# Value products of a whole batch in one block, one step later

## The edit

The value products of batch j move from step j to step j+1, all four chunks in one block, behind `scores_for_exp(now, 0)` and `output_rows`. The tiles of exponentials become eight and the value tiles three, so that they outlive the step. The copy to `avs` moves a step later, behind the second exponential. `context_back` comes after the third block of scores, and `context_turned` after the fourth. On VectorE the reciprocal moves behind the third reduction, and `cn` behind the top values.

```diff
--- before.py
+++ after.py
@@ -152,13 +152,13 @@
 
         qs = [sb(f"qs{i}", [KC, H * PW], BF16) for i in range(NB)]
         ks = [sb(f"ks{i}", [KC, H * PW], BF16) for i in range(NB)]
-        va = [sb(f"va{i}", [P, H, VW]) for i in range(2)]
+        va = [sb(f"va{i}", [P, H, VW]) for i in range(3)]
         mxt = [sb(f"mxt{i}", [P, H]) for i in range(2)]
         nrem = sb("nrem", [P, H])
         nparts_pad = sb("nparts_pad", [P, P], BF16)
         nparts = nparts_pad[:, 0:3 * H].rearrange("p (t h) -> p t h", t=3)
         nT = [sb(f"nT{i}", [KC, S], BF16) for i in range(4)]
-        pr = [sb(f"pr{i}", [P, HC * S]) for i in range(4)]
+        pr = [sb(f"pr{i}", [P, HC * S]) for i in range(2 * NC)]
         avs = sb("avs", [P, NC // 2 * S])
         rden = sb("rden", [P, H])
         cn = sb("cn", [P, D])
@@ -579,10 +579,10 @@
                 if not live(b):
                     return
                 pool.wait_ge(s["v_out"], b.group() + 1)
-                need(pool, s["av"], b.times(4, -4))
-                if b.base < 2:
-                    pool.wait_ge(s["zeroed"], 9)
-                pool.tensor_copy(va[b.base % 2][:, :, 0:DH],
+                need(pool, s["av"], b.times(4, -8))
+                if b.base < 3:
+                    pool.wait_ge(s["zeroed"], 11)
+                pool.tensor_copy(va[b.base % 3][:, :, 0:DH],
                                  v_all[:, bass.ds(b.times(1), 1), :].rearrange("p o (h d) -> p (o h) d", d=DH)
                                  ).then_inc(s["va_in"], 1)
 
@@ -740,8 +740,8 @@
                 if not live(b):
                     return
                 act.wait_ge(s["s2"], b.times(4, c + 1))
-                need(act, s["av"], b.times(4, c - 3))
-                act.activation(pr[c][:], bank[2 + c % 2][:], ACT.Exp, scale=SCALE).then_inc(s["ex"], 1)
+                need(act, s["av"], b.times(4, c - 7))
+                act.activation(pr[b.base % 2 * NC + c][:], bank[2 + c % 2][:], ACT.Exp, scale=SCALE).then_inc(s["ex"], 1)
 
             def maxima_out(b):
                 if not live(b):
@@ -820,15 +820,15 @@
                 if u == 2 and g is not None:
                     x_turned(g)
                 exps(j, 1)
+                weighted_out(j + (-1))
                 keep_residual(j + (-2))
                 exps(j, 2)
                 if u == 0 and g is not None:
                     ctx_turned(g)
-                context_out(j + (-1))
                 exps(j, 3)
                 if u == 2 and g is not None:
                     second_k(g)
-                weighted_out(j)
+                context_out(j + (-1))
                 if u == 3 and g is not None:
                     second_q(g)
                 normed_out(j + (-2))
@@ -957,7 +957,7 @@
             for t in va:
                 clear(t)
             rest_q(second)
-            dve.wait_ge(s["zeroed"], 7)
+            dve.wait_ge(s["zeroed"], 8)
             for t in va:
                 dve.memset(t[:, :, DH:DH + 1], 1.0).then_inc(s["zeroed"], 1)
 
@@ -1102,18 +1102,18 @@
                 residual_statistics(second)
                 maxes(ahead, 1)
                 residual_moments(second)
-                sums(last)
                 if u == 0 and g is not None:
                     norm(g)
-                normal_context(last)
                 if u == 1 and g is not None:
                     rest_k(g)
                 maxes(ahead, 2)
+                sums(last)
                 if u == 3 and g is not None:
                     rest_q(g)
                 if u == 2 and g is not None and g.base < NG - 1:
                     statistics(g + 1)
                 top_values(third)
+                normal_context(last)
                 normed(second)
                 if u == 3 and g is not None and g.base < NG - 1:
                     moments(g + 1)
@@ -1298,12 +1298,12 @@
                 if c == 0:
                     pe.wait_ge(s["va_in"], b.times(1, 1))
                     need(pe, s["av_out"], b.times(1))
-                wide = va[b.base % 2][:].rearrange("p h w -> p (h w)")
+                wide = va[b.base % 3][:].rearrange("p h w -> p (h w)")
                 to = c // 2 * S
                 for h, head in enumerate(heads_of(c)):
                     at = VW * head - HW * (c % 2)
                     mm = pe.matmul(bank[4][VW * h:VW * (h + 1), to:to + S], wide[:, at:at + VW],
-                                   pr[c][:, h * S:(h + 1) * S], start=c % 2 == 0, stop=c % 2 == 1,
+                                   pr[b.base % 2 * NC + c][:, h * S:(h + 1) * S], start=c % 2 == 0, stop=c % 2 == 1,
                                    tile_position=(0, VW * h), skip_group_check=True)
                 mm.then_inc(s["av"], 1)
 
@@ -1363,22 +1363,23 @@
                 ahead, now, last, second, third = j + 2, j, j + (-1), j + (-2), j + (-3)
                 if live(ahead):
                     scores_for_max(ahead, 0)
+                if live(now):
+                    scores_for_exp(now, 0)
                 if live(second):
                     output_rows(second)
+                if live(last):
+                    for c in range(NC):
+                        times_v(last, c)
+                if u == 0 and g is not None:
+                    turn_ctx(g)
                 if live(ahead):
                     scores_for_max(ahead, 1)
-                if live(now):
-                    scores_for_exp(now, 0)
-                if u == 0 and g is not None:
-                    turn_ctx(g)
                 if live(now):
                     scores_for_exp(now, 1)
                 if u == 1 and g is not None:
                     project_k(g, (1,))
                 if live(j + 1):
                     maxima_turned(j + 1)
-                if live(last):
-                    context_back(last)
                 if u == 2 and g is not None:
                     turn_x(g)
                 if live(ahead):
@@ -1387,17 +1388,16 @@
                     logits(third)
                 if live(now):
                     scores_for_exp(now, 2)
+                if live(last):
+                    context_back(last)
                 if u == 2 and g is not None:
                     project_q(g, (0,))
+                if live(ahead):
+                    scores_for_max(ahead, 3)
                 if live(now):
-                    times_v(now, 0)
-                    times_v(now, 1)
+                    scores_for_exp(now, 3)
                 if live(last):
                     context_turned(last)
-                if live(now):
-                    scores_for_exp(now, 3)
-                if live(ahead):
-                    scores_for_max(ahead, 3)
                 if q is not None:
                     count_group(q, j)
                 if live(second):
@@ -1408,9 +1408,6 @@
                     project_q(g, (1,))
                 if u == 1 and g is not None:
                     project_v(g)
-                if live(now):
-                    times_v(now, 2)
-                    times_v(now, 3)
 
             steps(step)
```

## The computation

```python
x = x + _L0_xattn_ref(_layernorm(x, axis=-1), ctx_1024, ctx_1024, L0_xattn_Wq, ...)
x = x + _L0_ffn_ref(_layernorm(x, axis=-1), L0_ffn_w_g, L0_ffn_c_fc, L0_ffn_c_proj)
...
# in _L0_xattn_ref, of heads Qh, Kh, Vh:
scores = jnp.einsum('bhqd,bhkd->bhqk', Qh, Kh) / jnp.sqrt(jnp.float32(Dh))
attn = jax.nn.softmax(scores, axis=-1)
ctx = jnp.einsum('bhqk,bhkd->bhqd', attn, Vh)
out = ctx.transpose(0, 2, 1, 3).reshape(B, S, D)
return out @ Wo + bo
```

## Where the time went without the edit

| what | value |
|---|---|
| three runs, median | 481.38 us (478.58 to 481.82) |
| profiled execution, its own time | 478.88 us |
| its span in the trace | 477.1 us |
| TensorE busy in the span | 369.1 us (77%) |
| VectorE / ScalarE / GpSimd busy | 295.6 / 247.3 / 252.8 us |
| from 60 to 210 us: reductions of row maxima (four per step) | 90 |
| from 60 to 210 us: `rden` reciprocal, `cn`, `xs` on VectorE, mean of one | 238, 290, 385 ns |

### Profiler output for the unedited kernel

One profiled execution on the slowest core, in us unless ns is written; L12 is line 12 of the kernel. 1 busy time (PEld: TensorE's weight loads), 2 busy tenths in 40 slices (PEclk: granted clock), 3 DMA queues, 4 the chain that ended last, 5 costly groups with the idle time before them and its releaser, 6 DMA issues. The chain is left out here.

```text
span 477.1 us, 12698 instructions
## 1 busy us (share of the span) xinstructions
PE 369.1 (77%) x4281; PEld 321.0 (67%) x4281; DVE 295.6 (62%) x888; ACT 247.3 (52%) x652; POOL 252.8 (53%) x426
## 2 busy tenths in 40 slices
PE   2453799999999998989988920099999999999700
PEld 1332577787877776777766610099999999999700
DVE  6741778888879788787856320054555564655547
ACT  2112066776677677666646521045565555655344
POOL 3826323241676767676547677415555565555610
PEclk9999999999999999999979755579999999999965
DMA  5979969998773959758720101233424333341168
GB/s 147 355 203 191 283 215 292 268 258 182 153 163 110 214 124 189 157 100 197 159 78 30 38 28 34 64 105 101 136 74 121 102 88 107 95 122 47 33 256 273
DMA packets 80262, 70.29 MB, mean 147 GB/s; under 512 B 6365, under 2 KB 68071, under 8 KB 80208
## 3 DMA queue, kind: packets, MB, share of 16 engines
q1 hardware_dynamic: 75600, 61.20, 51.9%
q0 software_dynamic: 4608, 8.40, 5.6%
HBM read 31.50 MB, written 39.26 MB: 148 GB/s over the span
## 5 line engine op out<-in xcount | busy, mean ns | idle before, releaser
L688 POOL DMA_INDIRECT result_d<-rows x80 | 77.7, 971 | 71.6 <-ACT rows L870 43.9
L972 DVE TENSOR_REDUCE mxt<-bank 128x4 f32<-128x512 f32 x128 | 87.1, 683 | 24.3 <-PE bank L1278 23.1
L744 ACT ACTIVATE pr<-bank 128x512 f32<-128x512 f32 x128 | 76.2, 597 | 34.2 <-PE bank L1293 33.8
L1456 PE MATMUL bank<-w,v_all 128*128 128x128 f32 x640 | 77.7, 275 | 0.0
L1456 PEld LDWEIGHTS bank<-w,v_all 128*128 128x128 f32 x640 | 74.7, 192 | 0.0
L646 POOL DMA_INDIRECT slots_d<-stage,slotig x64 | 64.7, 1011 | 17.9 <-issue 17.9
L1292 PE MATMUL bank<-qs,ks 96*128 96x128 bf16 x512 | 70.7, 224 | 1.1 <-issue 1.1
L1293 PE MATMUL bank<-nT,pick 96*128 96x128 bf16 x512 | 70.5, 223 | 0.0
L1166 DVE SCALAR_TENSOR_TENSOR v_all<-bank,v_all 128x512 f32<-128x512 f32 x80 | 54.6, 690 | 21.8 <-ACT v_all L862 20.8
L862 ACT ACTIVATE v_all<-bank 128x512 f32<-128x512 f32 x80 | 47.8, 597 | 17.2 <-PE bank L1422 12.9
L1292 PEld LDWEIGHTS bank<-qs,ks 96*128 96x128 bf16 x512 | 55.0, 108 | 0.2 <-ACT pr L744 0.2
(11 more groups left out here) (150 smaller groups left out, 741.4 us busy)
## 6 DMA issues: line engine op xcount, KB each, us to landing
slots_d<-empty SPq DMA_DIRECT2D x40, 264.0 KB, 6.8
qs<-q_stack_d SPq DMA_DIRECT2D x16, 384.0 KB, 6.1
ks<-k_stack_d SPq DMA_DIRECT2D x16, 384.0 KB, 7.6
rows<-slots_d SPq DMA_DIRECT2D x40, 132.0 KB, 2.8
result_d<-zeros SPq DMA_DIRECT2D x8, 512.0 KB, 8.3
k_stack_d<-kp SPq DMA_DIRECT2D x8, 384.0 KB
q_stack_d<-qp SPq DMA_DIRECT2D x8, 384.0 KB
w<-in_L_ffn_c_fc SPq DMA_DIRECT2D x9, 256.0 KB
```

Of the source, the lines that this page charges most:

```text
L688: pool.indirect_dma_start(result_d, bass.IndirectOffsetOnAxis(ap=br[v % (2 * NCH)][:, t, D:D + 1].bitcast(I32), axis=0), ys[v % NCH][:, t, ...
L744: act.activation(pr[c][:], bank[2 + c % 2][:], ACT.Exp, scale=SCALE).then_inc(s["ex"], 1)
L972: dve.tensor_reduce(mxt[b.base % 2][:, HC * c:HC * c + HC], bank[c % 2][:].rearrange("p (h k) -> p h k", h=HC), AX.X, ALU.max).then_inc(s[ ...
L1456: mm = pe.matmul(bank[6 + i][:, t * D:(t + 1) * D], sq[i][:, f * CH + t * P:f * CH + (t + 1) * P], w2[w][:, f * D:(f + 1) * D], start=f == ...
```

## A guess before measuring

TensorE was taken to set the pace, busy 28.39 us of 30. Gaining 0.4 less 0.3 us a step, 3 us in 32 steps, less 1 at the ends, plus 2 for gaps, gave 481.4 minus 4, 477.4 us; range 467 to 488.

## Measured

Change in run time: +2.3%.

The changed kernel takes 487.06 us (median of 4 runs, 484.65 to 489.89) against 479.98 us for the kernel before (median of 4): 7 us slower by these medians, or 1.5%. The ratio on record is 1.0232, with a 95% interval of 1.0189 to 1.0275. It isn't the quotient of the two medians; it is near the 1.022 that 487.06 us gives against 476.51 us, the median of the 18 runs of the kernel before that were made beside the experiments, and by it the loss is 11 us. The time lies in the range, on the other side of the forecast.

What follows compares the result with a forecast made beforehand.

Steps and rivals of the forecast that it cites:

- The strongest rival: Follow-ups' rival on TensorE: one 1 us block of value products holds back scores for ScalarE and VectorE; about 487 us still.
- The waits for exponentials and for the last part of the maxima go, 0.4 us a step.: TensorE, attention steps: value products a step later find exponentials ready and cover the maxima's last part, sparing 0.4 us a step.
- TensorE will wait 0.3 us a step for `avs`.: ScalarE copies `avs` after the second exponential; TensorE has only about 0.65 us of work meanwhile, so loses 0.3 us a step.
- No further wait for `cn` and `xs`: TensorE has two score blocks, 0.67 us, while VectorE makes them; much replaces the existing `xs` wait, so nothing was added.
- The sum.: Attention steps: 0.4 less 0.3 us a step, 3 us in 32 steps, less about 1 us once at the ends.
- 2 us more for gaps that a single block spares.: TensorE: value products in one block leave fewer gaps, an allowance of 2 us more gain over the kernel.
- The other side.: Late context stalls TensorE at both transposes and holds VectorE: 0.2 us a step lost, about 488 us; slower by over 1%, 0.22.

## Afterwards

### Why the prediction was wrong

The forecast was 477.4 us, 4 us faster; measured were 487.06 against 479.98, 7 us slower (11 by the ratio on record, 1.0232), inside the range given (467 to 488).

**The main cause is the way of the context behind the products: ScalarE's copy `avs`, TensorE's transpose, VectorE's reciprocal and `cn`, TensorE's second transpose, and `xs` behind it. The change moved all of it to the late part of a step, each part close to the engine that waits for it.** Two runs show it. With the copy to `avs` alone put ahead of the second exponential, the ratio to the kernel before fell from 1.0232 to 1.0082 (interval 1.0045 to 1.0119). With the transposes, the reciprocal, `cn` and the copy of the turned context also back in their old places (and the last two blocks of scores in their old order), and only the value products a step later, it was 0.9921 (0.9884 to 0.9957): 472.78 us against 476.51. The two parts of the chain thus cost about 1.5% and 1.6%, and the products in one block, a step later, none of it. Four steps at full clock say the same without the spread of the runs: 27.81 us in the kernel before, 29.16 in the changed one, 28.35 with the early copy and 27.40 with the chain back. The strongest rival, that a block of 1 us of products starves the other engines of scores, falls with the second run. The reverse also holds: in the kernel before, the chain moved late by itself gave 504.92 us, ratio 1.0632, though there it also fell behind that step's exponentials.

Step by step:

- *The waits for exponentials and for the last part of the maxima go, 0.4 us a step.* They went: on the queue of weight loads they were 5.3 and 4.0 us in 22.5 steps, 0.41 us a step, and neither is in the rows of the changed kernel. The forecast came to its 0.4 in another way, by counting the wait for the maxima twice, once for the weight load (1.9 us in 100) and once for the matmul behind it (0.9), though both rows show one pause (at 152.5 us the load had waited 0.65 us and its matmul 0.47); without the second, its rows gave 0.35. It also left out that TensorE's wait for the turned maxima `nT` shrinks, from 0.20 to 0.13 us a step.
- *TensorE will wait 0.3 us a step for `avs`.* Right in mechanism and nearly in size: 7.8 us in 21 steps, 0.37 us a step on that queue; in one step the matmul waited 0.57 us.
- *No further wait for `cn` and `xs`: TensorE has two blocks of scores, 0.67 us, in hand, and much of the wait for `avs` replaces the one for `xs`.* This is the step that failed. Per step the wait for `cn` rose by 0.35 us (8.9 us in 21 steps after, 1.6 in 22.5 before) and that for `xs` by 0.10 (4.9 and 2.9). Before, TensorE had two blocks of scores, the logits and half of the value products (0.57 us) between its two transposes of the context; the change left it two blocks of scores, beside a projection in some steps. VectorE can begin only behind the first transpose: it sat idle for it 7.9 us in 21 steps, once 0.96 us, and in that step its `cn` ended 1.7 us after the transpose began. The forecast had also left out that every fourth step puts 0.81 us of statistics between the reciprocal and `cn`, and another 0.67 us for the queries. These waits are no echo of the one for `avs`: with the copy early and no wait for `avs` left, those for `cn` and `xs` were 0.85 us a step, against 0.66 in the changed kernel. The idea that one wait stands in for another was thus half right: of 0.37 us a step for `avs`, about half was passed on and half came back.
- *The sum.* With 0.45 us where I put nothing, a gain of 0.1 us a step becomes a loss of 0.34: 0.37 for `avs`, 0.35 for `cn` and 0.10 for `xs`, less 0.41 and the 0.07 for `nT`. Four steps went from 27.81 to 29.16 us, which is the same 0.34. Over 32 steps that would be 11 us. In the profiled runs 8.6 us had come together by the 29th of the 32 copies of `nT`, one a step; then the granted clock of the kernel before fell, to 0.66 on the mean from 240 to 250 us, in steps that the changed kernel ran at 1.00, and at the last copy 6.0 us were left.
- *2 us more for gaps that a single block spares.* No run measures this by itself. With the chain back in place, everything that the later products bring came to 0.8%, about 4 us, or 0.10 us a step, and not the 13 us that 0.4 us a step would be: there TensorE waits 10.2 us in 150 for `xs`, where it had waited 2.9. From the order of TensorE's list the likely reason is that the products no longer lie ahead of the second transpose and of `xs`, so that TensorE comes to them sooner than VectorE has them; no run tests this alone. VectorE's load doesn't explain it, as it was busy 25.91 us of 30 there, which leaves more than 0.9 us a step idle.
- *The other side.* I named this outcome with its mechanism, late context that stalls TensorE at both transposes, and gave slower by over 1% a chance of 0.22. I weighed it at 0.2 us a step and 488 us; measured were 0.34 us a step. That 487.06 us lies so near to 488, and inside the range, is partly luck.

VectorE could not use its idle time: in one step of the changed kernel the logits for the top values lay ready by 146.1 us, but their maximum ran at 148.46, behind the reciprocal, which waited for TensorE until 147.56. The Trainium skill, "TensorE: Matmul & The Clock Gate", section "Architectural detail: the array is 16× 32×32, not 1× 128×128", says that ScalarE's and VectorE's queues are strict FIFO, while TensorE's can pull weight loads ahead; by that rule one early wait holds everything behind it, and the trace agrees.

On top of the early copy, `cn` right behind the reciprocal gave 484.97 us against 476.88, ratio 1.0141 (1.007 to 1.0212), so it didn't win back what was left. The wait for `cn` fell from 13.6 to 8.9 us in 150 and that for `xs` rose from 4.9 to 11.0, and four steps took 29.01 instead of 28.35 us at full clock. In the profiled run the clock fell besides, in two steps from 60 to 210 us, which took 8.78 and 8.88 us instead of 7.30; how much of the median is the clock's stays open.

### What to carry to other kernels

When work moves by a step, follow its result through every engine and back to the one that sets the pace, and place each link by when it is needed; a link whose input is ready early, with its engine idle, should be taken at once (`avs`, with ScalarE idle for 0.9 us beside the finished products). Ask too what the moved work had been covering: half of the value products had filled TensorE's time while VectorE made `cn` and `xs`; moved away, they cover another wait and, as it seems from the order of the list, open these. Waits along one chain neither simply add nor replace each other: 0.37 us a step taken from its head brought back 0.20, and the rest went to the next link. So add up the waits of all links per step, before and after, and hold the balance against the length of a step: here it was 0.34 us for both.

### What the runs showed of the hardware

TensorE's clock can fall in the middle of steps that look busy. In the run with `cn` right behind the reciprocal TensorE was busy only 0.51 us of the microsecond from 124 us and 0.54 of the next; within that second one the granted clock began to fall, from 1.00 to 0.50, from 2.4 to 1.2 GHz, and it was back at 1.00 at 129 us. The step took 8.78 us, the same step four earlier 7.30. Such a pair doesn't always bring a fall: in the same run TensorE was busy 0.47 and 0.66 us from 117 to 119 us and the clock stayed at 1.00. From 60 to 230 us the kernel before and the changed one had no such fall in their profiled runs; the one with the chain back had one (0.83 on the mean from 90 to 100 us) and in the one with only the chain moved late it was 0.83 on the mean from 160 to 170 and again from 190 to 200 us. The Trainium skill, "TensorE: Matmul & The Clock Gate", section "What's actually happening", says that the gate passes either half or all pulses and is set by how busy TensorE has been; the rows at 0.50 and 1.00, and the fall behind the gaps, agree. Waits can thus cost more than their own length, though no run changes the clock alone.
